# Expert tiles ordered by batch, and one batch's output sums made between the expert tiles

### What does this kernel compute?

```python
def _L0_ffn_ref(x, W_gate, b_gate, W_e, b_e):
    logits = x @ W_gate + b_gate
    _, top_idx = jax.lax.top_k(logits, TOP_K)          # TOP_K = 2 of 8 experts
    y_all = jax.nn.relu(jnp.einsum('bsd,edh->bseh', x, W_e) + b_e)
    y = jnp.take_along_axis(y_all, top_idx[..., None], axis=2)
    return y.mean(axis=2)
x = L0_attn_x
x = _layernorm(x + _L0_attn_ref(x, L0_attn_Wq, L0_attn_Wk, L0_attn_Wv, L0_attn_Wo), axis=-1)
x = _layernorm(x + _L0_ffn_ref(x, L0_ffn_W_gate, L0_ffn_b_gate, L0_ffn_W_e, L0_ffn_b_e), axis=-1)
```

### What was edited?

The expert tiles are cut by batch. The first 9 (`AHEAD`) are full tiles of first-batch rows; their table is made by DVE in small pieces while the second batch is routed. The other 30 (`LATER`) are first the rest of the first batch's rows, then what remains; their table is made in pieces between the first 9 tiles' bias additions, and the stores of zeros are issued between the first loads. By tile 23 (`FIRST_HALF_BY`) all rows of the first batch are through. POOL then gathers them and makes the sums with two additions per token tile, and DVE and ACT normalize a token tile after each of the expert tiles in `COMBINE_AT` (27 to 37). The second batch's 8 token tiles go through PE after the last expert tile, as before. The expert matmuls write to `st[:, 2 + par]` instead of `sm[:, par]`. Several loops of DVE, ACT, POOL and SyncE are written out instead of looped.

```diff
+AHEAD = -(-(2 * S - E * (P - 1)) // P)
+LATER = TILES - AHEAD
+HALVES = 2 * E
...
+FIRST_HALF_BY = 2 * S // P + E - 1
+COMBINE_AT = [FIRST_HALF_BY + 4 + (3 * t) // 2 for t in range(QT)]
+assert COMBINE_AT[-1] < TILES
...
+            def store_out(t):
+                sp.wait_ge(y_done, t + 1)
+                sp.dma_start(out[t * P:(t + 1) * P, :], y_out[:, t % 2]).then_inc(y_stored[t % 2], 16)
+
+            sp.wait_ge(tab_ready, 1)
             for par in range(2):
-                sp.wait_ge(y_stored[par], 16 * (NT // 2) + 16)
+                sp.wait_ge(sent[par], 16 * QT)
+            for k in range(AHEAD):
+                load_tile(k, k % 2)
+                if k == 2:
+                    sp.wait_ge(padtab_ready, 1)
+                if 2 <= k < 6:
+                    pad_region(2 * k - 4)
+                    pad_region(2 * k - 3)
+            sp.wait_ge(tab_ready, 2)
+            sp.wait_ge(padded, 16 * E)
+            for par in range(2):
+                sp.wait_ge(sent[par], 16 * NT)
+            for k in range(AHEAD, TILES):
+                load_tile(k, k % 2)
+                if k - 3 in COMBINE_AT:
+                    store_out(COMBINE_AT.index(k - 3))
+            for t in range(NT):
+                if t >= QT or COMBINE_AT[t] + 3 >= TILES:
+                    store_out(t)
+            for par in range(2):
+                sp.wait_ge(y_stored[par], 16 * (NT // 2))
...
+            def gather(t):
+                j = t % GOT
+                for k in range(2):
+                    pool.indirect_dma_start(got[:, j, k, :], None, experts_out[0:(FIRST_HALF_BY if t < QT else TILES) * P, :],
+                                            bass.IndirectOffsetOnAxis(ap=pos_all[:, t, k:k + 1], axis=0)
+                                            ).then_inc(got_rows[j], 16)
+
+            def add_up(t):
+                j, par = t % GOT, t % 2
+                pool.wait_ge(got_rows[j], (t // GOT) * 32 + 32)
+                if t >= 2:
+                    pool.wait_ge(y_done, t - 1)
+                settle()
+                pool.tensor_tensor(zsum[:, par], got[:, j, 0], got[:, j, 1], ALU.add).then_inc(zsum_part, 1)
+                pool.wait_ge(zsum_part, t + 1)
+                pool.tensor_tensor(zsum[:, par], zsum[:, par], x1_all[:, t * D:(t + 1) * D], ALU.add).then_inc(zsum_ready, 1)
+
+            def experts_sent(tiles):
+                for par in range(2):
+                    pool.wait_ge(y_sent[par], 16 * ((tiles + 1 - par) // 2) + 16)
+                settle()
+
+            pool.wait_ge(x1_kept, NT + 2)
+            pool.wait_ge(pos_kept, 1)
+            experts_sent(FIRST_HALF_BY)
+            gather(0)
+            gather(1)
+            for t in range(QT):
+                if t + 2 < QT:
+                    gather(t + 2)
+                add_up(t)
+            experts_sent(TILES)
+            for t in range(QT, NT):
+                if t >= QT + GOT:
+                    pool.wait_ge(sum_ready, t - GOT - QT + 1)
                     settle()
-                    for k in range(2):
-                        pool.indirect_dma_start(got[:, j, k, :], None, experts_out[:, :],
-                                                bass.IndirectOffsetOnAxis(ap=gpos[:, j, k:k + 1], axis=0)
-                                                ).then_inc(got_rows[j], 16)
+                gather(t)
...
+            act.wait_ge(tab_ready, 1)
             turn_tile(0, 0)
-            with act.Fori(0, TILES // 2) as i:
-                for par in range(2):
-                    turn_tile(i * 2 + par + 1, 1 - par)
-                    send_tile(i * 2 + par, par)
-            send_tile(TILES - 1, 0)
-
-
-            with act.Fori(0, NT // 2) as i:
-                for par in range(2):
-                    std(i * 2 + par + NT, par)
+            for k in range(TILES):
+                if k + 1 < TILES:
+                    turn_tile(k + 1, 1 - k % 2)
+                if k == AHEAD:
+                    act.wait_ge(tab_ready, 2)
+                send_tile(k, k % 2)
+                if k in COMBINE_AT:
+                    std(COMBINE_AT.index(k) + NT, COMBINE_AT.index(k) % 2)
+            for t in range(QT, NT):
+                std(t + NT, t % 2)
...
+            def early_tables():
+
+
+                dve.wait_ge(count_ready, 1)
+                step(nc.vector.tensor_copy(cnt[:, :], ot[:, 2 * E:3 * E]))
+                dve.sem_inc(cnt_kept, 1)
+                tiles_of(full0[:, :], steps128[:, :, 1:1 + NT // 2], ALU.is_ge)
...
+            def late_tables():
+
+
+                dve.wait_ge(count_ready, 2)
+                step(nc.vector.tensor_copy(cnt[:, :], ot[:, 2 * E:3 * E]))
+                dve.sem_inc(cnt_kept, 1)
+                step(nc.vector.tensor_tensor(padtab[:, :], cnt[0:1, :], eoff[0:1, :], ALU.add))
+                dve.sem_inc(padtab_ready, 1)
...
+            own = QT * 10 + 1
+            step(nc.vector.tensor_copy(half_seen[:, :], sofar[:, 0]))
+            dve.sem_inc(half_kept, 1)
+            first = early_tables()
+            for t in range(QT, NT):
+                if t + 1 < NT:
+                    norm_tile(t + 1, (t + 1) % 2, own)
+                    own += 1
+                route_tile(t, t % 2, own)
+                own += 9
+                next(first, None)
...
+            second = late_tables()
+            for k in range(AHEAD):
+                next(second, None)
+                add_bias(k, k % 2)
+            for _ in second:
+                pass
+            for k in range(AHEAD, TILES):
+                add_bias(k, k % 2)
+                if k in COMBINE_AT:
+                    t = COMBINE_AT.index(k)
+                    dve.wait_ge(zsum_ready, t + 1)
+                    moments(t + NT, t % 2, zsum[:, t % 2], own + t)
+                    if t >= 2:
+                        dve.wait_ge(y_stored[t % 2], 16 * (t // 2))
+                    normed(t + NT, t % 2, zsum[:, t % 2], y_out[:, t % 2]).then_inc(y_done, 1)
+            own += QT
+
+
+            def measure(t):
+                dve.wait_ge(sum_ready, t - QT + 1)
+                moments(t + NT, t % 2, sum_bank[(t - QT) % GOT], own + t - QT)
+
+            def finish(t):
+                dve.wait_ge(y_stored[t % 2], 16 * (t // 2))
+                normed(t + NT, t % 2, sum_bank[(t - QT) % GOT], y_out[:, t % 2]).then_inc(y_done, 1)
+
+            measure(QT)
+            for t in range(QT, NT):
+                if t + 1 < NT:
+                    measure(t + 1)
+                finish(t)
...
+            pe.wait_ge(we_loaded, 16 * (E + E // 2))
+            pe.wait_ge(tab_ready, 1)
+            pe.wait_ge(z_done, NT + 2)
             turn_tile(0, 0)
...
+            with pe.Fori(0, (AHEAD - 1) // 2) as i:
                 for par in range(2):
-                    turn_tile(i * 2 + par + 1, 1 - par)
-                    expert(i * 2 + par, par)
+                    k = i * 2 + par + 1
+                    turn_tile(k + 1, par)
+                    expert(k, 1 - par)
+            pe.wait_ge(tab_ready, 2)
+            with pe.Fori((AHEAD - 1) // 2, (TILES - 1) // 2 - 1) as i:
+                for par in range(2):
+                    k = i * 2 + par + 1
+                    turn_tile(k + 1, par)
+                    expert(k, 1 - par)
+            turn_tile(TILES - 1, 0)
+            expert(TILES - 2, 1)
...
+            def add_x1(t):
+                if t >= QT + GOT:
+                    pe.wait_ge(y_done, t - GOT + 1)
+                nc.tensor.matmul(sum_bank[(t - QT) % GOT], ident[:, :], x1_all[:, t * D:(t + 1) * D], start=True, stop=False,
                                  skip_group_check=True)
 
-            def add_experts(t, j):
+            def add_experts(t):
+                j = (t - QT) % GOT
                 pe.wait_ge(got_rows[j], (t // GOT) * 32 + 32)
-                nc.tensor.matmul(st[:, j], ident[:, :], got[:, j, 0], start=False, stop=False, skip_group_check=True)
-                nc.tensor.matmul(st[:, j], ident[:, :], got[:, j, 1], start=False, stop=True, skip_group_check=True
+                nc.tensor.matmul(sum_bank[j], ident[:, :], got[:, j, 0], start=False, stop=False, skip_group_check=True)
+                nc.tensor.matmul(sum_bank[j], ident[:, :], got[:, j, 1], start=False, stop=True, skip_group_check=True
                                  ).then_inc(sum_ready, 1)
 
-            add_x1(0, 0)
-            add_x1(1, 1)
-            with pe.Fori(0, NT // GOT - 1) as i:
-                for j in range(GOT):
-                    t = i * GOT + j
-                    add_experts(t, j)
-                    add_x1(t + 2, (j + 2) % GOT)
-            for t in range(NT - GOT, NT):
-                add_experts(t, t % GOT)
+            pe.wait_ge(x1_kept, NT + 2)
+            for t in range(QT, QT + 2):
+                add_x1(t)
+            for t in range(QT, NT):
+                add_experts(t)
```

(146 more changed lines are left out.)

154 lines of the change are left out of this document (97 added, 57 removed).

### What does the profiler show before the change?

The page is one execution under the profiler, slowest core; times in us unless marked ns, Lnnn a source line. Parts: engine busy times, 40 slices in busy tenths (PEclk is TensorE's granted clock), DMA queues, the critical chain, the costliest instruction groups (busy, mean ns, idle before and its releaser), DMA issues.

```text
span 922.9 us, 18230 instructions
## 1 busy us (share of the span) xinstructions
PE 856.1 (93%) x4825; PEld 395.7 (43%) x4858; DVE 590.4 (64%) x1244; ACT 427.4 (46%) x632; POOL 223.8 (24%) x406
## 2 busy tenths in 40 slices
PE   6999699999999999999999997899964999999696
PEld 2646244443444444444444442455542444444232
DVE  3679788888888888888888881377762111111166
ACT  0322456576765766666666666543320333333110
POOL 3333212212232122321223211143440000000363
PEclk9999789999999999999999997999985999999799
DMA  9445232112220222202221000357734444444476
GB/s 339 152 113 133 81 61 51 22 31 49 49 49 4 46 49 49 44 6 49 49 49 34 16 1 24 129 197 232 273 125 160 136 136 136 136 136 125 122 236 223
DMA packets 52426, 93.55 MB, mean 101 GB/s; under 512 B 9136, under 2 KB 20912, under 8 KB 52400
## 3 DMA queue, kind: packets, MB, share of 16 engines
q1 hardware_dynamic: 41088, 65.18, 27.4%
q0 software_dynamic: 5120, 16.78, 5.8%
q10 hardware_dynamic: 6192, 11.27, 3.2%
HBM read 57.95 MB, written 32.77 MB: 98 GB/s over the span
## 4 chain that ended last, share of the span: by engine, by line
PE 81%; DVE 7%; issue 4%; DMA 4%; ACT 2%; SPq 1%; POOL 1%; DVEq 0%; POOLq 0%; ACTq 0%
PE ot L1226 16%; PE sm L1350 15%; PE sm L1187 14%; PE st L1210 14%; PE st L1159 6%; PE st L1286 3%; PE sm L1185 3%; PE st L1342 2%; PE sm L1198 2%; DMA attn<-experts_out,gpos 1%; PE ot L1159 1%; PE ot L1170 1%; DMA out<-attn 1%; PE sm L1305 1%; DVE stat L986 1%
## 5 line engine op out<-in xcount | busy, mean ns | idle before, releaser
L929 DVE TENSOR_REDUCE pmax<-sm 128x1 f32<-128x512 f32 (+3 forms) x432 | 268.7, 666 | 52.7 <-PE sm L1187 51.8
L754 ACT ACTIVATE arena<-st 128x1024 f32<-128x1024 f32 (+2 forms) x288 | 240.0, 881 | 90.8 <-PE st L1210 85.6
L1187 PE MATMUL sm<-k_ring,arena 96*128 96x512 bf16 (+3 forms) x768 | 207.9, 331 | 2.1 <-issue 0.3
L1210 PE MATMUL st<-arena,k_ring 99*128 99x512 bf16 (+3 forms) x768 | 186.2, 332 | 7.6 <-ACT arena L754 5.0
L1350 PE MATMUL sm<-arena,early 128*128 x312 | 142.3, 600 | 0.3 <-issue 0.3
L1226 PE MATMUL ot<-arena,v_ring 128*32 128x512 f32 (+2 forms) x1152 | 130.0, 544 | 1.7 <-ACT o_sb L746 1.7
L654 POOL TENSOR_SCALAR_AFFINE_SELECT arena<-arena 128x512 f32<-128x512 f32 x96 | 60.3, 635 | 234.9 <-ACT arena L754 234.8
L1098 DVE TENSOR_TENSOR early<-sm,attn 128x512 f32<-128x512 f32 x39 | 27.0, 692 | 135.1 <-PE sm L1350 135.1
L927 DVE TENSOR_REDUCE nmax<-sm 128x1 f32<-128x384 f32 (+3 forms) x176 | 101.7, 636 | 8.3 <-PE sm L1187 5.5
L1187 PEld LDWEIGHTS sm<-k_ring,arena 96*128 96x128 bf16 x768 | 73.0, 98 | 74.9 <-DVE pmax L929 29.8
L1210 PEld LDWEIGHTS st<-arena,k_ring 99*128 99x128 bf16 x768 | 64.2, 98 | 75.3 <-issue 28.9
(11 more groups left out here) (149 smaller groups left out, 786.6 us busy)
## 6 DMA issues: line engine op xcount, KB each, us to landing
early<-routed SPq DMA_DIRECT2D x39, 256.0 KB, 2.8
experts_out<-early ACTq DMA_DIRECT2D x39, 256.0 KB, 2.8
arena<-we SPq DMA_DIRECT2D x8, 1024.0 KB, 6.8
arena<-q_parts SPq DMA_DIRECT2D x16, 384.0 KB, 4.6
attn<-xT SPq DMA_DIRECT2D x4, 1024.0 KB, 11.2
arena<-q_parts SPq DMA_DIRECT2D x16, 256.0 KB, 4.3
x_res<-x SPq DMA_DIRECT2D x16, 256.0 KB, 2.9
out<-attn SPq DMA_DIRECT2D x16, 256.0 KB, 3.9
```

The source lines that it names most:

```text
L754: nc.scalar.activation(probs_at[s % NPROB][:, 2 * hp:2 * hp + 2, 0:w], st[:, 2 * hp:2 * hp + 2, 0:w], ACT.Exp, scale=SCALE).then_inc(exp_d ...
L929: return nc.vector.tensor_reduce(dst, src, AX.X, ALU.max)
L1187: ins = nc.tensor.matmul(sm[:, par, col:col + w], q_ring[0:ROWS, r, q_col(h, qt * P):q_col(h, qt * P) + P], k_ring[0:ROWS, r, k0:k0 + w], ...
L1210: ins = nc.tensor.matmul(st[:, h, 0:CH - c0], k_ring[0:MROW + 3, r, kb * P:(kb + 1) * P], q_ring[0:MROW + 3, r, q_col(h, half * CH) + c0:q ...
```

### What were the times without the change?

| | |
|---|---|
| time, median of 3 runs | 921.01 us (920.53 to 921.81) |
| the profiled execution's own time; its span | 924.91 us; 922.9 us |
| PE busy | 856.1 us (93%) |
| DVE, ACT, POOL busy | 590.4, 427.4, 223.8 us |
| expert matmuls, L1350 | x312, 142.3 us |
| layernorm of the output on DVE: statistics L986, normalizing L996 | 699 ns, 810 ns each |
| ACT copy L850, relu L856; DVE bias L1098 | 597, 630, 692 ns each |
| POOL copy of 128x512, L680 | 683 ns each |
| load of one expert tile, issue to landing | 2.8 us |

### Did it help?

Run time went down by 2.8%.

The changed kernel takes 896.53 us (median of 4 runs, 893.07 to 897.73) against 921.26 us before (median of 4 runs): ratio 0.9722, 95% interval 0.9702 to 0.9741. That is 24.7 us less by the medians. The profiled spans differ by more, 922.9 to 894.8 us, because the profiled execution of before was itself long (924.91 us). L numbers are lines of the kernel whose trace is read.

The account below looks back on a forecast made before the run. The prediction took the expert loop to be bound by PE, at a period near 3.9 us per tile. Minus 17 (start), minus 21 (tail), plus 2 (DMA traffic) and plus 2 (table pieces) gave minus 34: 887 us, range 877 to 899.

Parts of the forecast that it names:

- hole ahead of the experts: PE between its last routing matmul (690.88 us) and first expert matmul (708.25): 15 us go, plus 2 of slow first group: minus 17.
- shorter tail: After the last expert matmul: eight token tiles fewer save 2.6 us of store time each, minus 21 us.
- more DMA traffic in the expert loop: Expert loop: more DMA traffic is not free, plus 2 us; the combine work on DVE and POOL should hide.
- table steps during routing: Routing: DVE's table pieces, some three small operations in each of eight routing tiles, mostly hidden, plus 2 us.
- slow first group: First eight expert matmuls: they take 5.71 us where the next take 3.44; 2 us of this go.
- PE would turn (transpose) tile 0 beside the last routing step: End of routing: with the first nine tiles known early, expert matmuls start about 2 us after 690.88; 15 us go.
- The strongest way to the other side: Expert loop: late POOL additions or ordered stores starve PE, 5 us at each of eight combine steps, 930 us; slower 0.04.
- POOL's additions would hold DVE up: Expert loop: POOL's additions run late or hold DVE up, part of the way to 930 us.

### Why was the prediction right or wrong?

The prediction was 887 us, in a range of 877 to 899, as a sum of minus 17 us (hole ahead of the experts), minus 21 (shorter tail), plus 2 (more DMA traffic in the expert loop) and plus 2 (table steps during routing). The measured time is 896.5 us: the direction and the range held, but the time was 9.5 us over the forecast, and the step that priced the expert loop failed.

**The main cause of the gain** is the shorter tail. In the kernel before, everything after the last expert matmul took 62.2 us, in which PE was busy 46.4; after, it takes 36.7, because eight of the sixteen token tiles are gathered, summed, normalized and stored while PE still multiplies expert tiles. With these sums put back behind the loop and all else of the change kept, the kernel took 910.4 us instead of 896.5, 13.9 more. The early start is the second part: with it alone taken back the kernel took 905.05 us, 8.5 more. The other 2.3 of the 24.7 us no run assigns.

**The tail (forecast minus 21, measured minus 25.5 in the traces)** was right in its mechanism and a little undersized. It took 2.6 us for each token tile from the spacing of the stores alone. With 16 token tiles behind the loop, the same tile order gave a tail of 59.4 us, with 8 it gave 36.7: 2.8 us each. The remaining 2.8 us, between 62.2 and 59.4, come with the other parts of the change; which of them was not tried.

**The start (forecast minus 17: 15 for the hole and 2 for the slow first group of matmuls behind it; measured minus 13.3 and minus 0.8)** missed in the step that PE would turn (transpose) tile 0 beside the last routing step, with the first expert matmul some 2 us after the last routing matmul of before. It came at 694.95 us. The table was ready, but the load was not: the first two loads need two credits that ScalarE gives only after its last routing work, and SyncE stood 15.7 us for them. With only these credits given early, the first expert matmul came 4.70 us after the last gate matmuls began instead of 7.15 (20.8 before). The part of 2 us for the slow first group came by less than half. Its matmuls still took 4.92 us, where they had taken 5.71 and the others take 3.44, as the granted clock was 0.50 of full, 1.2 GHz, from 688 to 694.9 us, where PE was busy 3.86 of 6.9 us. The Trainium skill, on the page "TensorE: Matmul & The Clock Gate", section "What's actually happening", says that the slow state is the default and activity releases it; this trace agrees, 0.50 in that stretch and 1.00 in the 89.1 us of unbroken work.

**The expert loop (forecast plus 2, measured plus 10.7, or plus 11.5 beside the 0.8 gained in its first group)** is the step that failed most: "More DMA traffic in the loop is not free; I put 2 us on it." What cost was above all the order of the transfers in one queue, which this term left out: PE waited for loads that stood behind stores. SyncE issues the loads one after another with the stores of zeros and the output stores, and waits for each one's condition before it goes on. The load of the fourth expert tile stood behind the stores of zeros, which need the counts of all tokens: PE, which turns the fourth tile before it multiplies the third, waited 2.5 us, and the eight matmuls behind the wait took 5.39 us instead of 3.44: the mean granted clock was 0.69 from 707.5 to 713.0 us, after a stretch of 6.4 us in which PE was busy 3.90. Near the end two loads stood behind output stores that wait for DVE; PE waited 1.1 and 1.7 us for them, and the two tiles came 2.1 and 2.4 us behind the pace. With the credits given early and the stores of zeros moved two loads on, the kernel took 888.95 us; with the output stores moved one load on, 890.89; with both, 883.63, where PE itself has no wait for a load left.

More traffic did have a part in it. The two loads near the end took 4.7 and 5.2 us to land, where the median is 3.0 and none took over 3.3 with the sums put back behind the loop. With the output stores moved, single loads still took up to 5.6 us, and PE waited for none of them: issued in time, they had the slack. By an estimate from these rows a late issue alone would not have stopped PE either: it was ready for the two loads 3.6 us after their issue, and the usual landing takes 3.0. By that estimate it took both together. With both edits the loop is 154.6 us against 152.4 before, 2.2 more and close to the 2 of the forecast; that is luck in part, as it holds 3.2 us lost in the first three tiles (2.3 before). 1.1 us of them is a wait of PE that goes back to DVE, which makes the table of the later tiles ahead of its first bias addition. The prediction had no term for these table steps.

**The strongest way to the other side** had named this mechanism, a store in order ahead of the next tile's load, but at 5 us in each of eight places. It struck in two, which came 4.5 us behind the pace together; the loads otherwise have slack, as two tiles are 7.7 us and a load lands in 3.0 us.

**DVE and POOL side by side.** The prediction also feared that POOL's additions would hold DVE up. DVE's bias took 691 ns where it had taken 692, in the loop's last 55.6 us too, of which POOL was busy 31.2. The Trainium skill, "SBUF — State Buffer", section "SBUF: two separate sides", has DVE and GpSimd lock each other out only in some of DVE's operations, such as those with two SBUF inputs while GpSimd reads SBUF. The bias reads one input from PSUM, and the trace agrees with the page. DVE's normalizing of the sums took 545 ns each time in the loop, but none of the eight ran beside an addition, so their meeting was not tried. During routing the same operation took up to 1009 ns; one of 0.92 us began at 608.37 us, POOL's copy of a tile at 608.38.

**The table steps during routing (plus 2)** cannot be told from scatter. The matmul that ranks the rows of token tile 14 starts at 686.42 us, where it had started at 685.59, 0.8 us later. But attention and routing, alike in code, end up to 3.0 us apart in the profiled executions of the variants (the last gate matmuls begin at 687.80 us in the changed kernel and at 684.78 with only the output stores moved one load on).

### What carries over to other kernels?

When work is moved into a busy stretch, price the queue that issues its transfers as well as the engines that compute it: put every transfer that the bottleneck engine needs ahead of any whose condition comes later, and look through what else a load waits for, down to initial credits given by an engine that is still busy and to a count that its own engine makes late. A wait of 2.5 us for one load was followed here by matmuls that took another 2.0 us longer. Where a loop has a steady pace in the trace, count tiles times pace against the clock of each stretch: the lost time then shows where it is, here in 3 tiles at the start and 13 at the end.

### What did the runs show of the hardware?

- DVE normalized 128x512 float32 in 545 ns when the operand lay in SBUF, for all eight sums made by POOL, and in 810 ns when it lay in PSUM, as for those made by PE. From SBUF during routing it took 545 to 1009 ns. The Trainium skill, "VectorE: DVE Perf Modes", sections "The perf-mode tier table" and "Why PSUM operands drop a tier", has this operation twice as fast per float32 element from SBUF as from PSUM; the trace agrees in direction, the whole instruction being 1.5 times as fast. The instances at L1064 (two more from PSUM, under the name `ot`, took the same 810), nanoseconds as least, median, largest:

```profile
L1064 DVE TENSOR_SCALAR x<-z,mv,rstd x16: 545/820/1009, 591.8 to 684.4; 128x512 f32<-128x512 f32 x16
L1064 DVE TENSOR_SCALAR attn<-a_tok,mv,rstd x8: 545/545/546, 813.0 to 857.2; 128x512 f32<-128x512 f32 x8
L1064 DVE TENSOR_SCALAR attn<-sm,mv,rstd x6: 809/810/810, 875.1 to 890.3; 128x512 f32<-128x512 f32 x6
```

- POOL added two 128x512 float32 tiles in 1.27 us each time, where it had copied one in a mean of 0.68 us. Two additions and two gathers of 0.96 plus 0.30 us are 5.1 us of POOL for a token tile, inside the 5.8 us that 1.5 expert tiles take.
- A 256 KB output store landed in a median of 2.2 us after, against 3.9 us before, when all sixteen were issued in the tail beside the gathers.
